# The first gate's sums between the fourth and fifth scores, and the second piece of w1 in three passes throughout

**Profile.** The page is one execution under the profiler, slowest core; times in us unless marked ns, Lnnn a source line. Parts: engine busy times, 40 slices in busy tenths (PEclk is TensorE's granted clock), DMA queues, the critical chain, the costliest instruction groups (busy, mean ns, idle before and its releaser), DMA issues.

```text
span 110.5 us, 2352 instructions; the slowest of 8 cores (109.1 to 110.5 us)
## 1 busy us (share of the span) xinstructions
PE 104.4 (94%) x867; PEld 75.5 (68%) x867; DVE 75.6 (68%) x196; ACT 73.4 (66%) x126; POOL 66.2 (60%) x64
## 2 busy tenths in 40 slices
PE   6998899999999999999999999999999999999980
PEld 3433575868898887566567677886557667988980
DVE  2818727999979664599979973364573999973042
ACT  4934877594378799998799978998756952503000
POOL 7940078598499989744799999298309369000000
PEclk9999999999999999999999999999999999999999
DMA  1989999999999999999868574699800039990011
GB/s 58 190 278 327 328 318 308 292 268 288 251 240 341 168 203 387 381 277 320 284 177 228 139 266 129 255 242 304 258 9 0 0 34 160 207 168 0 6 47 47
DMA packets 14615, 22.61 MB, mean 205 GB/s; under 512 B 2118, under 2 KB 5446, under 8 KB 14604
## 3 DMA queue, kind: packets, MB, share of 16 engines
q1 hardware_dynamic: 13616, 20.63, 64.0%
q0 software_dynamic: 832, 1.69, 9.2%
q10 hardware_dynamic: 156, 0.14, 0.5%
HBM read 22.19 MB, written 0.26 MB: 203 GB/s over the span
## 4 chain that ended last, share of the span: by engine, by line
PE 54%; DVE 15%; POOL 10%; ACT 9%; DMA 6%; issue 3%; SPq 1%; DVEq 0%; ACTq 0%
PE ps L1640 6%; POOL rot L543 6%; DMA xk<-in_x_keys 6%; PE ps L1591 5%; PE ps L1450 5%; PE ps L1416 5%; PE ps L1382 5%; POOL wq_lo L537 4%; ACT kt L729 3%; PE ps L1484 3%; DVE h_lo L945 3%; DVE wq_lo L962 3%; PE ps L1219 2%; PE ps L1196 2%; PE ps L393 2%
## 5 line engine op out<-in xcount | busy, mean ns | idle before, releaser
L537 POOL TENSOR_TENSOR wq_lo<-wq_raw,wq_hi 128x512 fp32r<-128x512 f32 x9 | 13.3, 1491 | 8.6 <-ACT wq_hi L677 8.5
L393 PE MATMUL ps<-wq_hi,h_lo 128*128 128x512 f32 x36 | 15.6, 432 | 0.1
L395 PE MATMUL ps<-wq_hi,h_hi 128*128 128x512 f32 x36 | 14.2, 394 | 0.0
L394 PE MATMUL ps<-wq_lo,h_hi 128*128 128x512 f32 x36 | 14.1, 391 | 0.0
L1298 PE MATMUL ps<-twos 128*128 128x512 f32 (+2 forms) x22 | 10.5, 627 | 1.6 <-DVE twos L869 1.1
L772 ACT ACTIVATE probs<-ps 128x512 f32<-128x512 f32 (+1 forms) x16 | 10.9, 703 | 1.2 <-PE ps L1428 0.8
L624 POOL TENSOR_TENSOR w_lo<-w,w_hi_later 128x512 fp32r<-128x512 f32 (+1 forms) x8 | 7.8, 998 | 5.6 <-DVE h_lo L1104 4.6
L1022 DVE CUSTOM_DVE_ANT_0 masked<-ps,mask_late 128x512 bf16<-128x512 f32 x16 | 10.5, 688 | 0.8 <-PE ps L1382 0.7
L1298 PEld LDWEIGHTS ps<-twos 128*128 128x128 f32 x22 | 4.6, 228 | 7.3 <-issue 4.9
L1382 PE MATMUL ps<-kt,qt 128*128 128x512 f16 (+1 forms) x32 | 9.1, 328 | 0.4 <-ACT v_sb L746 0.2
L552 POOL TENSOR_TENSOR wm<-wm 128x512 f32<-128x512 f32 x5 | 7.1, 1430 | 3.8 <-ACT wm L672 3.5
(11 more groups left out here) (171 smaller groups left out, 268.2 us busy)
## 6 DMA issues: line engine op xcount, KB each, us to landing
wm<-in_wmod SPq DMA_DIRECT2D x4, 1024.0 KB, 9.8
w<-in_w1t SPq DMA_DIRECT2D x3, 1024.0 KB, 10.0
w<-in_w2t SPq DMA_DIRECT2D x3, 1024.0 KB, 8.9
wm<-in_wmod SPq DMA_DIRECT2D x4, 512.0 KB, 9.2
wq_raw<-in_qkv_w SPq DMA_DIRECT2D x2, 1024.0 KB, 12.0
xk<-in_x_keys SPq DMA_DIRECT2D x4, 256.0 KB, 6.4
wq_raw<-in_qkv_w SPq DMA_DIRECT2D x4, 256.0 KB, 9.0
ow<-in_out_w SPq DMA_DIRECT2D x1, 1024.0 KB, 12.2
```

Source lines behind the costliest of these rows:

```text
L393: eng.matmul(out_ap, l_lo, r_hi, start=k == 0, stop=False, skip_group_check=True)
L394: eng.matmul(out_ap, l_hi, r_lo, start=False, stop=False, skip_group_check=True)
L395: mm = eng.matmul(out_ap, l_hi, r_hi, start=False, stop=k == len(lhs) - 1, skip_group_check=True)
L537: pool.tensor_tensor(wq_lo[:, n, k, :], wq_raw[:, n, k, :], wq_hi[:, n, k, :].bitcast(F32), ALU.subtract).then_inc(s_wql_pool, 1)
```

**Old kernel.**

| what | value |
|---|---|
| median of 3 runs | 112.61 us (112.55 to 113.03) |
| profiled execution, its own time | 112.29 us |
| its span (the slowest of 8 cores) | 110.5 us |
| spans of the cores | 109.1 to 110.5 us |
| TensorE products busy | 104.4 us (94%) |
| VectorE busy | 75.6 us (68%) |
| ScalarE busy | 73.4 us (66%) |
| GpSimd busy | 66.2 us (60%) |
| chain that ended last, TensorE's share | 54% |
| chain that ended last, ScalarE's and VectorE's share | 9% and 15% |

**Computes.**

```python
mod = (_silu(L0_c) @ L0_wmod).reshape(L0_c.shape[0], 6, 1, -1)
sa, ca, ga, sb, cb, gb = (mod[:, 0], mod[:, 1], mod[:, 2], mod[:, 3], mod[:, 4], mod[:, 5])
ga = (2 * (ga >= 0) - 1) * jnp.maximum(jnp.abs(ga), 0.25)      # the first gate
gb = (2 * (gb >= 0) - 1) * jnp.maximum(jnp.abs(gb), 0.25)
h = _layernorm(x, axis=-1) * (1 + ca) + sa
x = x + ga * _L0_attn_ref(h, qkv_w, qkv_b, out_w, out_b)       # 32 heads of 16, rotary, causal
h = _layernorm(x, axis=-1) * (1 + cb) + sb
x = x + gb * _L0_ffn_ref(h, c1_w, c2_w, w1, w2t)
# ffn: inter = x @ c1_w.T @ c2_w.T picks one unit in each block of 32 (argmax);
#      h = relu(x @ w1[picked].T), out = h @ w2t[picked]
```

**Patch.** In the attention, the sums of the first gate go ahead of the fifth score; the transposes of the last key tile's second half go behind the first scores by key; ScalarE's copies follow that order, and the first contexts wait for the keys' copy in place of the gate's. In the second half, blocks 0 and 1 of w1's second piece are in three passes as its blocks 2 and 3 are, taken in the order 2, 3, 1, 0, with their parts made behind those of the third piece.

```diff
--- before.py
+++ after.py
@@ -244,8 +244,9 @@
         POOL_LOW = [(0, 0), (0, 1), (0, 2), (0, 3), (1, 0), (1, 1), (2, 1), (2, 2), (2, 3)]
         DVE_LOW = [(1, 2), (1, 3), (2, 0)]
 
-        WHOLE_W1 = [(n, k) for n in range(NP - 1) for k in range(KB // 2)]
-        SPLIT_W1 = [(n, k) for n in range(NP) for k in range(KB) if (n, k) not in WHOLE_W1]
+        WHOLE_W1 = [(n, k) for n in (0, 2) for k in range(KB // 2)]
+        SPLIT_W1 = [(n, k) for n in range(3) for k in range(KB // 2, KB)] + [(1, 1), (1, 0)] + [(3, k) for k in range(KB)]
+        W1_ORDER = [range(KB), (2, 3, 1, 0), range(KB), range(KB)]
 
         BANKS_T = {"k0": [4, 5], "k1": [6, 7], "k2": [4, 5], "k3": [6, 7], "q": [4, 5]}
 
@@ -386,13 +387,13 @@
 
             return wm[:, MOD_SLOTS[t], 0, :] if t == STEPS[GA] else gate_bc[:, 1, :]
 
-        def three_passes(eng, out_ap, lhs, rhs, ks):
+        def three_passes(eng, out_ap, lhs, rhs, ks, first=0, last=KB - 1):
 
             for k in ks:
                 (l_hi, l_lo), (r_hi, r_lo) = lhs[k], rhs[k]
-                eng.matmul(out_ap, l_lo, r_hi, start=k == 0, stop=False, skip_group_check=True)
+                eng.matmul(out_ap, l_lo, r_hi, start=k == first, stop=False, skip_group_check=True)
                 eng.matmul(out_ap, l_hi, r_lo, start=False, stop=False, skip_group_check=True)
-                mm = eng.matmul(out_ap, l_hi, r_hi, start=False, stop=k == len(lhs) - 1, skip_group_check=True)
+                mm = eng.matmul(out_ap, l_hi, r_hi, start=False, stop=k == last, skip_group_check=True)
             return mm
 
         block = ctx.enter_context(nc.Block())
@@ -752,9 +753,10 @@
             copy_keys(1, range(1, 2))
             copy_keys(2, range(1, 2))
             copy_values(1)
+            copy_values(2)
+            act.wait_ge(s_modsum, DONE[GA])
+            act.activation(gate_bc[:, 0, :], ps[:, BANKS_MOD[STEPS[GA]], :], ACT.Copy).then_inc(s_modout, 1)
             weigh(1, range(0, 2))
-            copy_values(2)
-            copy_keys(3, range(1, 2))
 
             def copy_max_rows(g):
                 act.wait_ge(s_t2, g + 1)
@@ -794,13 +796,10 @@
                     copy_contexts(1)
                 exponentials(g, 0)
                 if g == 0:
+                    copy_keys(3, range(1, 2))
                     copy_values(3)
                 if g + 1 < QUADS - 1:
                     copy_max_rows(g + 1)
-                if g == 0:
-
-                    act.wait_ge(s_modsum, DONE[GA])
-                    act.activation(gate_bc[:, 0, :], ps[:, BANKS_MOD[STEPS[GA]], :], ACT.Copy).then_inc(s_modout, 1)
                 exponentials(g, 1)
 
             def copy_units(n):
@@ -1437,7 +1436,7 @@
 
                     if part == 0:
                         pe.wait_ge(s_vcp, TB)
-                        pe.wait_ge(s_modout, DONE[GA])
+                        pe.wait_ge(s_kc[1], TB)
                     elif part == 1:
                         pe.wait_ge(s_cx, 1)
                     else:
@@ -1493,7 +1492,9 @@
             scores_by_query(1)
             scores_by_query(2)
             scores_by_query(3)
-            transpose_keys(3, range(1, 2))
+
+            pe.wait_ge(s_kc[1], 2)
+            mod_sums(STEPS[GA])
             scores_by_query(4)
             transpose_queries(1)
             scores_by_query(5)
@@ -1504,6 +1505,9 @@
             scores_by_query(8)
             qkv(V[3], range(1, 2))
             scores_by_key(0, 0)
+
+            pe.wait_ge(s_modout, DONE[GA])
+            transpose_keys(3, range(1, 2))
             scores_by_query(9)
             qkv(V[3], range(2, 3))
             scores_by_query(10)
@@ -1511,9 +1515,6 @@
             transpose_with_max(1)
             scores_by_query(11)
             scores_by_query(12)
-
-            pe.wait_ge(s_kc[1], TB)
-            mod_sums(STEPS[GA])
             scores_by_query(13)
             scores_by_key(0, 1)
 
@@ -1579,8 +1580,9 @@
                                    start=k == 0, stop=k == KB - 1)
                 mm.then_inc(s_r, 1)
 
-            def units(n, ks=range(KB)):
+            def units(n, ks=None):
                 at, cols = PIECES[n]
+                ks = ks or W1_ORDER[n]
                 if n == 2:
                     pe.wait_ge(s_modout, DONE[GB])
                 for k in ks:
@@ -1595,8 +1597,8 @@
                         pe.wait_ge(s_h2l, 1 + k // (KB // 2))
                     pe.wait_ge(s_w1l, SPLIT_W1.index((n, k)) + 1)
                     mm = three_passes(pe, ps[:, BANKS_H[n], 0:cols], [(h2_hi[:, i, :], h2_lo[:, i, :]) for i in range(KB)],
-                                      [(w1_hi(n, i), w1_lo[n][:, i, :]) for i in range(KB)], [k])
-                if ks[-1] == KB - 1:
+                                      [(w1_hi(n, i), w1_lo[n][:, i, :]) for i in range(KB)], [k], W1_ORDER[n][0], W1_ORDER[n][-1])
+                if ks[-1] == W1_ORDER[n][-1]:
                     mm.then_inc(s_hp, 1)
 
             def block_scores():
```

**Effect.** The edit hardly moved the run time (-0.46%).

The kernel takes 112.24 us (median of 9 runs, 111.72 to 112.71) against 112.61 us before: a ratio of 0.9954, with a 95% interval of 0.9934 to 0.9974. By that ratio it is 0.3 to 0.7 us faster, with 0.5 us as the middle; the two medians are 0.37 us apart. The prediction was 112.4 us.

What follows compares the result with a forecast made beforehand. The prediction took TensorE to bound the kernel at both places, busy for 94% of the span. Its sum was 112.61 - 0.33 + 0.1 = 112.4 us, range 111.8 to 112.9 us.

Steps and rivals of the forecast that it cites:

- the saved product work reaches the end: After w1's second piece: all that follows is TensorE work in a row, so the 0.33 us saved reaches the end.
- the saving is 0.33 us: Second piece of w1: two whole float32 blocks take 1.72 us, six passes replacing them about 1.39 us.
- the low parts come in time: Second piece of w1: GpSimd's new pair is ready at about 86.9 and 88.1 us; TensorE should not wait.
- the gate's sums and the key transposes only change places: Attention: the sums' 0.86 us and last key transposes' 0.45 us swap places; TensorE's total is the same.
- a new wait on ScalarE costs 0.1 us net: Attention: late value copy and maxima copies delay a score product up to 0.25 us; this part put at +0.1 us.
- the attention's stretch is TensorE work with hardly a gap: Attention: the changed stretch lies on the chain of waits as TensorE work; TensorE is busy for 94% of the span.
- GpSimd's gate chain gains little: Attention: GpSimd's gate chain gains little, since the weighing ahead of it moves later by as much.
- the prediction's upper figure: Attention: the new wait of the score product that needs the maxima was put at up to 0.25 us.
- strongest way to slower: Attention: late value copy and maxima hold up several score products; two or three quads lose 0.3 us each, ending about 113.2 us.

**Why the prediction was right in its outcome and a little short in its sum.**

The main cause of the gain is shown: the second piece of w1 takes TensorE 2.72 us in twelve passes, where two whole float32 blocks and six passes took 3.11 us, in a stretch where TensorE's queue sets the end. That is 0.39 us, and with this part alone the kernel ran at 0.9966 of the time before (0.9946 to 0.9987), 0.38 us less by that ratio. The whole change was measured at 0.9954 (0.9934 to 0.9974). That the middle of this interval stands for 0.5 us and not for 0.4 us is within the measurement.

**That the saved product work reaches the end: right.** Behind the piece TensorE has no new wait: from the first of the sums with w2 to its last product it takes 12.04 us before and after. The step from the first passes of w1 to these sums fell from 9.90 us to 9.51 to 9.56 us over the cores, and rose to 10.23 us when the two other blocks were made whole instead, with a time of 1.0044 (1.0022 to 1.0065). A whole block costs 0.86 us both times. The Trainium skill (FP8 and Floating Point Precision, TensorE Precision Notes) says that a true float32 product makes four passes through the array. The traces agree in size, as 0.86 us is 3.8 times the 0.227 us of one pass; the form with high and low parts makes three.

**That the saving is 0.33 us: mis-sized, it is 0.39 us.** The prediction priced six passes at 1.39 us, so that twelve would have been 2.78 us. The twelve took 2.72 us, 0.227 us each: the new six cost 1.36 us and not 1.39 us, and the six that were there already became shorter by 0.03 us as well.

**That the low parts come in time: right, and only because of the order.** They were predicted for 86.9 and 88.1 us; the last was done near 88.0 us, and the first pass that waits for it starts at 88.86 us. With the blocks taken in the order 0, 1, 2, 3, TensorE stood idle for 1.10 us until GpSimd was done, and the time was 1.0107 of before (1.0087 to 1.0127).

**That the gate's sums and the key transposes only change places: right.** They take 0.86 and 0.45 us before and after.

**That a new wait on ScalarE costs 0.1 us net: the wait is there, the cost is not.** The prediction delayed the value products by the full 0.86 us of the sums, so that ScalarE's last value copy would start near 54.0 us and hold up its copies of the maxima. The copy started at 53.71 us. About 0.1 us of the difference is that the attention began 0.09 us earlier on this core than on the one before, and about 0.2 us is an old wait that the prediction had not seen: before, the weights of the seventh score were held for 0.33 us by the third value copy, and this copy now goes ahead of ScalarE's weighing. TensorE then waits twice for a short time, 0.16 us for the last value copy and 0.25 us at the score product that needs the maxima; that second one is the wait that the prediction named, and that it hangs on the maxima is read from the times at which they end. That its 0.25 us equals the prediction's upper figure is chance, for the copies ended at 55.10 us and not at 55.4 us, and TensorE came to them earlier too. The first products of the contexts lag by 0.15 us on the slowest cores (9.37 us after the first score against 9.22 us), and 0.03 us are left at the projection: 25.96 us after the first score before and 25.99 us after, on the quickest cores. What took up the rest was not followed. With the gate's move alone the time was 1.0007 of before (0.9990 to 1.0023): no effect that can be measured, and none of the size of the piece of w1. That interval alone would also allow the 0.1 us; the 0.03 us rest on the traces.

**That the attention's stretch is TensorE work with hardly a gap: only in part.** On the slowest core before, the chain of waits ran through VectorE's work on the scores for some 2.4 us, from 50.88 to 53.3 us, between the old places of the transposes and the sums. After, it is TensorE's from the sums on to the end of the value products. TensorE's total work stayed the same, and the outcome did not turn on this.

**That GpSimd's gate chain gains little: right.** GpSimd began to form the gate at 55.31 us before and 55.41 us after, although ScalarE read the sums out 6.2 us earlier, because the weighing and adding ahead of it moved later.

The sum of the terms as measured on the traces is -0.39 + 0.03 = -0.36 us, where the prediction had -0.33 + 0.1 = -0.23 us. Both terms were off to the same side. Its strongest way to slower, score products held up over several quads, did not come: the lag shrank and did not add up.

**What to carry to other kernels.**

Where an engine's queue is full to the end, as TensorE's is here, a change is worth what it takes out of that queue, and moving work inside the queue was worth nothing here: price the work that is removed, and treat the move as a question of which small waits it opens and closes. For such waits read the weight loads beside the products, since a wait of 0.33 us showed only there. When a cheaper form of a product needs parts from another engine, list when each part is ready and when it is used; here the order of four blocks decided between a gain of 0.38 us and a loss of 1.0 us.

**What the runs showed that was not expected.**

The second piece's twelve passes stepped by 0.227 us (2.72 us in all; 2.72 to 2.75 us over the cores), and its six passes before by 0.232 us (1.39 us), both at a granted clock of 1.00. That the row of passes is unbroken does not explain it: the first piece's six passes stand in the same row after, and take 1.38 us, 0.230 us each, in both kernels. Why they differ was not tried.

Some cores lose 0.2 to 1.0 us in the attention in a stop that no other engine ends, in every kernel here, and often the slowest core is such a one. On the slowest core before, it is in the chain of waits:

```profile
63.06 0.22 PE ps L1416 x4
63.28 0.32 issue
63.61 0.28 PE ps L1416 x2
```

and on the slowest core after, in TensorE's timeline, at another place:

```profile
68.07 0.54 PE L1449 MATMUL ps<-probs,v_sb 128*32 128x96 f32 x22
68.91 0.22 PE L1449 MATMUL ps<-probs,v_sb 128*32 128x32 f32 x2 [0.30 <-issue]
```

The place and the core change from run to run, the cause stays open, and a stop of this size is as large as the effect that was measured.
